# A graph layer's first 60 microseconds: weights ahead of node blocks, and node blocks moved from step -1 into steps 0 and 1

### What is the reference?

```python
# x (50000, 256) f32; src, dst (25000,) int32, dst sorted; W1 (512, 512), W2 (512, 256)
x_i, x_j = x[dst], x[src]
feat = concatenate([x_i, x_j - x_i], axis=-1)
msg = relu(feat @ W1 + b1) @ W2 + b2
agg = segment_sum(msg, dst, 50000) / (segment_sum(ones, dst, 50000) + 1e-8)
return layernorm(x + agg)           # over the 256 features, eps 1e-5, no scale or bias
```

### What was edited?

The SyncE queue loads block 0, then waits for W1 before block 1 and for W2 before blocks 2 and 3, then b2 and the tail; b2 leaves ScalarE's queue. ScalarE rounds W2 before it splits the x of group 0; VectorE does both W1 rests and the W2 rest before block 0's statistics and the first splits. The splits of the second half of group 0 come before the root of block 1. Blocks 3 to 6 leave step -1: step 0 has blocks 3 to 9, step 1 blocks 10 to 14, and the other 82 go evenly over steps 2 to 19. In step 0 TensorE runs each quarter of layer 1 ahead of the transposes of group 1. The tail's statistics and its root move from before step -1 to behind step 0.

```diff
-FIRST_BLOCKS = 7
+EARLY_BLOCKS = (3, 10, 15)
 def blocks_before(u):
-    return FIRST_BLOCKS + (BLOCKS - FIRST_BLOCKS) * u // FILL_STEPS
+    if u < 2:
+        return EARLY_BLOCKS[u]
+    return EARLY_BLOCKS[2] + (BLOCKS - EARLY_BLOCKS[2]) * (u - 2) // (FILL_STEPS - 2)
 ...
             if u < 0:                                     # step_blocks
-                return [(b, b % SLOTS, b // SLOTS) for b in range(AHEAD, FIRST_BLOCKS)]
+                return []
 ...                                                       # SyncE
-            for b in range(SLOTS - 1):
-                load_block((b, b, 0))
-            sp.dma_start(tail, ...).then_inc(tail_in, 16)
+            load_block((0, 0, 0))
+            sp.wait_ge(w1_in, 16)
+            load_block((1, 1, 0))
             sp.wait_ge(same_ready, 1)
             sp.dma_start(same_dram..., same_bf[:, :]).then_inc(same_out, 16)
+            sp.wait_ge(w2_in, 16)
+            for b in range(2, SLOTS - 1):
+                load_block((b, b, 0))
+            sp.dma_start(b2_row[:, :], b2.partition_broadcast(P)).then_inc(b2_in, 16)
+            sp.dma_start(tail, ...).then_inc(tail_in, 16)
 ...                                                       # ScalarE
-            act.dma_start(b2_row[:, :], b2.partition_broadcast(P)).then_inc(b2_in, 16)
 ...
             def normalise_tail():
+                act.wait_ge(tail_var, 1)
+                nc.scalar.activation(t_std...).then_inc(tail_root, 1)
                 act.wait_ge(tail_ready, 1)
 ...
+            act.wait_ge(w2_in, 16)
+            nc.scalar.activation(w2_hi[:, :, :], w2_raw, ACT.Copy).then_inc(w_hi, 1)
             split_x(0, 0, 0)
             split_x(0, 0, 1)
-            act.wait_ge(w2_in, 16)
-            nc.scalar.activation(w2_hi[:, :, :], w2_raw, ACT.Copy).then_inc(w_hi, 1)
             root((0, 0, 0))
             normalise_rows((0, 0, 0))
-            root((1, 1, 0))
             split_x(0, 0, 2)
             split_x(0, 0, 3)
+            root((1, 1, 0))
             normalise_rows((1, 1, 0))
-            act.wait_ge(tail_var, 1)
-            nc.scalar.activation(t_std...).then_inc(tail_root, 1)
 ...                                                       # TensorE, step
                 for c in range(HC):
+                    if u == 0:
+                        layer1(u, par, c)
                     if live(u + 1) and c % 2 == 0:
                         turn_x(u + 1, 1 - par, c)
                         turn_x(u + 1, 1 - par, c + 1)
                     if u < 0 and c == 1:
                         turn_table(3, deg_row)
-                    if live(u):
+                    if live(u) and u > 0:
                         layer1(u, par, c)
 ...                                                       # VectorE: the order after the carries
+            w1_lo[:, 2:4]; w1_lo[:, 0:2]; columns(2, put); w2_lo
+            block_stats(0); split_x(0, 0, 0); split_x(0, 0, 1); block_scale(0)
+            carry, deg_row; block_stats(1)
+            split_x(0, 0, 2); split_x(0, 0, 3); block_scale(1); block_stats(2)
-            columns(2, put); w1_lo[:, 2:4]; carry, deg_row; block_stats(0); w1_lo[:, 0:2]
-            split_x(0, 0, 0); split_x(0, 0, 1); w2_lo; block_scale(0); block_stats(1)
-            split_x(0, 0, 2); split_x(0, 0, 3); block_scale(1); block_stats(2)
-            <statistics, reciprocal and shift of the tail>
+            def tail_scale():
+                <statistics, reciprocal and shift of the tail>
 ...
             def finish_degrees():                         # after step 0
+                tail_scale()
                 columns(3, inv_deg[:, :, :]).then_inc(cols_ready, 1)
```

More of the change, by code:

```diff
@@ L274, in _ @@
                          dst[FULL * EROW - 1:EDGES].rearrange("(q e) -> q e", q=1)).then_inc(dst_in, 16)
-            for b in range(SLOTS - 1):
-                load_block((b, b, 0))
-            sp.dma_start(tail, x[BLOCKS * BLOCK:NODES, :].rearrange("(p r) f -> p r f", p=TAIL)).then_inc(tail_in, 16)
+            load_block((0, 0, 0))
+            sp.wait_ge(w1_in, 16)
+            load_block((1, 1, 0))
             sp.wait_ge(same_ready, 1)
             sp.dma_start(same_dram.rearrange("(q e) -> q e", e=EROW), same_bf[:, :]).then_inc(same_out, 16)
+            sp.wait_ge(w2_in, 16)
+            for b in range(2, SLOTS - 1):
+                load_block((b, b, 0))
+            sp.dma_start(b2_row[:, :], b2.partition_broadcast(P)).then_inc(b2_in, 16)
+            sp.dma_start(tail, x[BLOCKS * BLOCK:NODES, :].rearrange("(p r) f -> p r f", p=TAIL)).then_inc(tail_in, 16)
             for blk in ahead_blocks():
@@ L422, in normalise_tail @@
             def normalise_tail():
+                act.wait_ge(tail_var, 1)
+                nc.scalar.activation(t_std[:, :], t_stats[:, :, 2], ACT.Sqrt, bias=eps[0:TAIL, :], scale=1.0 / FEAT)\
+                    .then_inc(tail_root, 1)
                 act.wait_ge(tail_ready, 1)
@@ L463, in _ @@
             nc.scalar.activation(w1_hi[:, 0:2], w1_raw[:, 0:2], ACT.Copy).then_inc(w_hi, 1)
+            act.wait_ge(w2_in, 16)
+            nc.scalar.activation(w2_hi[:, :, :], w2_raw, ACT.Copy).then_inc(w_hi, 1)
             split_x(0, 0, 0)
             split_x(0, 0, 1)
-            act.wait_ge(w2_in, 16)
-            nc.scalar.activation(w2_hi[:, :, :], w2_raw, ACT.Copy).then_inc(w_hi, 1)
             root((0, 0, 0))
             normalise_rows((0, 0, 0))
-            root((1, 1, 0))
             split_x(0, 0, 2)
             split_x(0, 0, 3)
+            root((1, 1, 0))
             normalise_rows((1, 1, 0))
-            act.wait_ge(tail_var, 1)
-            nc.scalar.activation(t_std[:, :], t_stats[:, :, 2], ACT.Sqrt, bias=eps[0:TAIL, :], scale=1.0 / FEAT)\
-                .then_inc(tail_root, 1)
             act.wait_ge(b1_in, 16)
@@ L686, in _ @@
                                          ALU.mult, ALU.add).then_inc(carry_ready, 1)
-            columns(2, put[:, :, :]).then_inc(cols_ready, 1)
             dve.wait_ge(w_hi, 1)
@@ L690, in _ @@
                 .then_inc(w_lo, 1)
+            dve.wait_ge(w_hi, 2)
+            nc.vector.tensor_tensor(w1_lo[:, 0:2], w1_raw[:, 0:2], w1_hi[:, 0:2].bitcast(F32), ALU.subtract)\
+                .then_inc(w_lo, 1)
+            columns(2, put[:, :, :]).then_inc(cols_ready, 1)
+            dve.wait_ge(w_hi, 3)
+            nc.vector.tensor_tensor(w2_lo[:, :, :], w2_raw, w2_hi[:, :, :].bitcast(F32), ALU.subtract).then_inc(w_lo, 1)
+            block_stats((0, 0, 0))
+            split_x(0, 0, 0)
+            split_x(0, 0, 1)
+            block_scale((0, 0, 0))
             dve.wait_ge(carry_turned, 1)
@@ L694, in _ @@
                                          ALU.mult, ALU.add).then_inc(rows_ready, 1)
[L695 to L703, removed]
             block_stats((1, 1, 0))
@@ L708, in _ @@
             block_stats((2, 2, 0))
[L709 to L717, removed]
+            def tail_scale():
+                dve.wait_ge(tail_in, 16)
+                for n in range(0, NODE_ROWS, 2):
+                    last = pair_stats(t_stats[:, n:n + 2], tail[:, n:n + 2])
+                last.then_inc(tail_var, 1)
+                dve.wait_ge(tail_root, 1)
+                nc.vector.reciprocal(t_rstd[:, :], t_std[:, :]).then_inc(tail_chain, 1)
+                dve.wait_ge(tail_chain, 1)
+                nc.vector.scalar_tensor_tensor(out=t_shift[:, :], in0=t_stats[:, :, 1], scalar=-1.0, in1=t_rstd[:, :],
+                                               op0=ALU.mult, op1=ALU.mult).then_inc(tail_ready, 1)
             def add_residual(s, par):
```

### What did one profiled run look like?

One profiled execution on the slowest core, in us unless ns is written; L12 is line 12 of the kernel. 1 busy time (PEld: TensorE's weight loads), 2 busy tenths in 40 slices (PEclk: granted clock), 3 DMA queues, 4 the chain that ended last, 5 costly groups with the idle time before them and its releaser, 6 DMA issues.

```text
span 1007.2 us, 14153 instructions
## 1 busy us (share of the span) xinstructions
PE 945.7 (94%) x4715; PEld 790.4 (78%) x4715; DVE 720.0 (71%) x1339; ACT 630.5 (63%) x1235; POOL 698.4 (69%) x711
## 2 busy tenths in 40 slices
PE   2599999999999999999999999999999999999991
PEld 1478888888888888878888888888888888888891
DVE  5669999999989989875666566565566656556553
ACT  3777777787788788665565555555555555555551
POOL 6557667666666666467777777777777777777743
PEclk9799999999999999999999999999999999999995
DMA  7998999889889989722223223323323332333311
GB/s 237 307 321 298 313 312 310 315 304 311 318 300 322 321 296 318 258 81 73 78 77 88 87 88 93 96 92 94 101 93 95 99 102 92 99 104 100 99 57 42
DMA packets 65557, 181.04 MB, mean 180 GB/s; under 512 B 14245, under 2 KB 22074, under 8 KB 65484
## 3 DMA queue, kind: packets, MB, share of 16 engines
q1 hardware_dynamic: 35416, 108.99, 30.7%
q0 software_dynamic: 28224, 69.34, 22.5%
q10 hardware_dynamic: 1844, 1.81, 0.6%
HBM read 110.91 MB, written 76.94 MB: 187 GB/s over the span
## 4 chain that ended last, share of the span: by engine, by line
PE 77%; issue 6%; DMA 5%; POOL 4%; ACT 4%; DVE 3%; POOLq 0%; ACTq 0%; SPq 0%; DVEq 0%
PE l L552 15%; PE l L548 15%; PE l L550 15%; PE turn L538 8%; PE l L564 7%; PE l L562 7%; PE l L563 7%; DMA xj<-in_x_dram,take 4%; PE l L580 3%; POOL out_dram L345 2%; POOL xj L338 1%; ACT l L438 1%; POOL xi L338 1%; ACT hold L457 1%; DVE n_stats L652 1%
## 5 line engine op out<-in xcount | busy, mean ns | idle before, releaser
L548 PE MATMUL l<-xt_hi,w_hi 128*128 128x512 f32 (+1 forms) x784 | 315.1, 402 | 0.0
L552 PE MATMUL l<-xt_hi,w_lo 128*128 128x512 f32 (+1 forms) x784 | 306.6, 391 | 0.0
L550 PE MATMUL l<-xt_lo,w_hi 128*128 128x512 f32 (+1 forms) x784 | 306.0, 390 | 0.0
L437 ACT ACTIVATE h_hi<-l,b_col 128x512 fp32r<-128x512 f32 x196 | 134.5, 686 | 262.3 <-PE l L552 261.7
L730 DVE TENSOR_TENSOR h_lo<-l,h_hi 128x512 fp32r<-128x512 f32 x196 | 135.3, 690 | 194.1 <-ACT l L438 194.1
L345 POOL DMA_INDIRECT out_dram<-hold,put x196 | 210.1, 1072 | 74.7 <-issue 57.3
L338 POOL DMA_INDIRECT xi<-in_x_dram,take x196 | 190.9, 974 | 76.6 <-issue 47.2
L338 POOL DMA_INDIRECT xj<-in_x_dram,take x196 | 196.6, 1003 | 53.8 <-issue 46.3
L418 ACT ACTIVATE node<-node,n_shift,n_rstd 128x256 f32<-128x256 f32 x294 | 155.1, 594 | 46.8 <-DVE n_shift L666 46.6
L552 PEld LDWEIGHTS l<-xt_hi,w_lo 128*128 128x128 f32 x784 | 147.9, 189 | 31.3
L671 DVE TENSOR_TENSOR xt_lo<-turn,xt_hi 128x512 fp32r<-128x512 f32 x196 | 133.4, 681 | 52.5 <-ACT xt_hi L432 52.1
(11 more groups left out here) (76 smaller groups left out, 874.7 us busy)
## 6 DMA issues: line engine op xcount, KB each, us to landing
node<-in_x_dram SPq DMA_DIRECT2D x97, 512.0 KB, 6.0
out_dram<-node SPq DMA_DIRECT2D x97, 512.0 KB, 4.8
same<-same_dram SPq DMA_DIRECT2D x49, 128.0 KB, 3.3
xi<-in_x_dram,take POOLq DMA_INDIRECT x196, 2.9
xj<-in_x_dram,take POOLq DMA_INDIRECT x196, 3.4
out_dram<-hold,put POOLq DMA_INDIRECT x196, 2.4
hold<-in_L_gnn_W_dram ACTq DMA_DIRECT2D x1, 1024.0 KB, 11.1
hold<-in_L_gnn_W_dram ACTq DMA_DIRECT2D x1, 512.0 KB, 15.5
```

What stands on the lines that cost most here:

```text
L548: nc.tensor.matmul(l1[:, c % 2, cut], w1_hi[:, k, cols], xt_hi[:, par, k, cut], start=(k == 0), stop=False)
L550: nc.tensor.matmul(l1[:, c % 2, cut], w1_hi[:, k, cols], xt_lo[:, par, k, cut], start=False, stop=False)
L552: last = nc.tensor.matmul(l1[:, c % 2, cut], w1_lo[:, k, cols], xt_hi[:, par, k, cut], start=False, stop=(k == KC - 1))
```

### How long did it take before?

| | |
|---|---|
| median of three runs | 1008.93 us (1007.52 to 1009.77) |
| profiled execution: its own time, its span | 1009.0 us, 1007.2 us |
| PE busy | 945.7 us, 94% of the span |
| DVE, ACT, POOL busy | 720.0, 630.5, 698.4 us |
| DMA moved | 181.04 MB, mean 180 GB/s |
| chain that ended last | PE 77%, issue 6%, DMA 5%, POOL 4%, ACT 4%, DVE 3% |

### What happened to the run time?

Slower: a run takes 0.52% more time than it did.

The changed kernel took 1014.62 us (median of 8 runs, 1012.38 to 1016.22) against 1009.08 us before (median of 8, 1007.52 to 1009.88): ratio 1.0052, 95% interval 1.0041 to 1.0064, so 5.3 us slower (4.1 to 6.5) where 4.2 us faster was forecast. The execution in the trace took 1012.77 us with a span of 1011.0 us.

What follows compares the result with a forecast made beforehand. TensorE was taken as the bound once under way, so only the beginning counted: -3.0 - 3.2 + 2.0, about -4.2 us at the gate into step 1, giving 1004.7 us, range 1000.5 to 1009.0.

Steps and rivals of the forecast that it cites:

- The frame: From 60 us TensorE is busy without a gap, so a microsecond saved before the steady state should reach the end whole.
- the three terms at the gate: At the gate into step 1: earlier layer 1 -3.0 us, one block fewer -3.2, tail's statistics +2.0; sum about -4.2 us.
- layer 1 starts about 5 us earlier, 3 us of it reach the gate: Beginning: weights first, xi landing sooner, blocks 2 and 3 held back; about 5 us earlier, 3 us let reach the gate.
- one block fewer before the gate, 3.2 us: Before the gate: blocks 0 to 9, not 0 to 10; 1.05 MB less at 323 GB/s, about 3.2 us saved.
- the way to a slower kernel: Step 0: seven blocks' loads hold VectorE and so TensorE; gate some 5 us later, near 1014 us; chance of slower 0.14.
- the tail costs about 2 us at the gate: Tail's statistics, root and reciprocal move to right before the inv_deg columns at the gate: about 2 us lost.
- the rest of the fill has room for one block more: Fill after the gate: 82 blocks in 18 steps where it had 81; the 0.89 DMA share has room.

### Why was the prediction wrong?

The forecast was 1004.7 us with a range to 1009.0 us; measured were 1014.62 us. The frame held: TensorE is the bound from 60 us on, and what happens at the gate into step 1, where TensorE waits for VectorE's inverse degrees, goes nearly whole to the end. In the trace the gate came 2.20 us later, the first ReLU of a step, which ScalarE does behind TensorE's layer 1, was 2.2 us later at every step up to the tenth, and the last step 3.80 us. Two of the three terms at the gate failed, the gains of 3.0 and 3.2 us, and one cost behind it was put at nothing.

**The main cause.** Two parts of the change make it slower, and neither gains anything that pays for it. The node blocks moved from step -1 into steps 0 and 1 cost 2.5 us alone (ratio 1.0025 with only this done to the kernel before), and taking the move out of the changed kernel gave back 3.2 of 5.3 us. The statistics of the tail (the rows of x that the blocks leave over), put ahead of the inverse degrees, cost 2.8 us (1.0020 with them there, 0.9992 with them back ahead of step 0, blocks in the old place in both; with the blocks moved, 1.0052 and 1.0033, with intervals that overlap). With both undone, the new order of the beginning (weights ahead of the blocks on the wire, W2 rounded ahead of x, layer 1 ahead of the next group's transposes) left the time as it was: 1008.71 us, ratio 0.9992 (0.9983 to 1.0001). In the trace of the changed kernel the loss is 1.93 us for the tail at the gate, 0.26 us for the blocks there, and 1.71 us in the fill, the first 20 steps, at two pairs of steps with five blocks each. Moved alone, the blocks cost the same 1.7 us at the pairs and 0.8 us at the beginning: the gate was 0.23 us earlier, but TensorE then had half its clock for 5.57 us instead of 3.41.

**Forecast: layer 1 starts about 5 us earlier, 3 us of it reach the gate.** Wrong: it started at 28.79 us against 28.76, and no trace with the new order has it earlier (28.79 to 29.96). W1 and W2 did land earlier, 6.6 and 7.6 us after their issue instead of 11.1 and 15.5, and W2's rounding left the path. But ScalarE still loaded a table and normalised block 0 between the two halves of x, so that this stretch shrank by 0.77 us only, and x_i was transposed from 19.46 us and not from 17.95. VectorE's weight subtractions, pulled ahead, now ran beside the x_i gathers, and two gather issues took 2.03 and 2.48 us where they had taken 0.96 and 0.95. With the order of the beginning alone it can be told what this costs: the issue of the fourth gather started at 11.06 us against 10.97, took 2.49 us against 0.95, and x_i followed 6.07 us behind its end against 6.03, so the slow issue is nearly all of the 1.66 us that x_i was late there. In the changed kernel's own trace the first gather was 1.00 us later besides (8.04 us against 7.04), and x_i followed only 3.72 us behind the last issue. With the order of the beginning alone the gate came at 57.77 us against 57.74: this term was 0, not 3.

**Forecast: one block fewer before the gate, 3.2 us.** Wrong: with only the block move done to the kernel before, the gate came 0.2 us earlier. The term priced a block by bandwidth, but what set the time was the order in which one engine works. ScalarE's step 0 begins with the split of group 1 (rounding its x) and the ReLU of layer 1, and the blocks came behind them. Timeline of ScalarE in the changed kernel:

```profile
34.14 0.60 ACT L441 ACTIVATE xt_hi<-turn 128x512 fp32r<-128x512 f32 x1 [3.10 <-PE turn L544]
...
34.83 0.68 ACT L446 ACTIVATE h_hi<-l,b_col 128x512 fp32r<-128x512 f32 x1
...
35.97 2.08 ACT L424 ACTIVATE node<-node,n_shift,n_rstd 128x256 f32<-128x256 f32 x4
```

The statistics of block 2 were ready at 30.2 us, yet ScalarE stood idle for 3.10 us and normalised block 2 at 35.97 us; before it had done so at 31.38. The Trainium skill's page "PSUM — Partial Sum Buffer" ("Engine vs sequencer instructions") says that the queues of ScalarE, VectorE and GpSimd are strictly first in, first out, and this wait agrees with that. From there the delay ran through the slots: block 4 was stored at 43.71 us instead of 37.92, block 9 was loaded into the slot freed by it, and its statistics ended at 57.6 us, 0.26 us later than those of block 10 had ended before (57.36 us). The prediction named this path as the way to a slower kernel: VectorE waiting for the loads of the moved blocks, with the gate some 5 us later, near 1014 us. VectorE did wait 1.53 us for the load of block 9, and on this path the gain of one block fewer was lost; but it moved the gate by 0.26 us beyond that, and not by 5. That its 1014 us lies near the measured time is luck.

**Forecast: the tail costs about 2 us at the gate.** Right: 1.93 us in the changed kernel, from the end of the last block's statistics to the inverse degrees. With the blocks in their old place it came out by another split: the gate was 1.32 us later with the tail ahead of it, as VectorE reached the last block's statistics 0.64 us earlier, and 1.07 us came on top, as TensorE, after 4.20 us of idle time instead of 2.24, had half its clock until 64.73 us instead of 62.51.

**Forecast: the rest of the fill has room for one block more.** Wrong, and a term that was put at nothing. The DMA share does have room (0.89 to 0.92), but with 82 blocks on 18 steps two pairs of five-block steps follow each other, and VectorE is then late with the rests of x (what rounding leaves of x, which TensorE multiplies too): 0.82 and 0.89 us, 1.7 us in all. The two steps of delay are in all four traces with the pairs and in none of the three changed kernels without.

**What is not in the trace.** The traced execution accounts for 3.8 us: 2.2 at the gate, 1.7 at the pairs, 0.1 back at the end. The median of the runs is 1.85 us higher than that execution, and where this sits was not seen. Other traces show what can differ: in one with the same program up to the gate, layer 1 started 1.2 us later and the gate came at 61.97 us; TensorE had half its clock behind the gate for 4.68 to 5.64 us in four of them, against 3.46 us here; and two had half clock again at the end of the fill, of whose 1.6 us some 0.6 us stayed. The mean granted clock of those two was 0.982, and so it was in the two slowest executions of this kernel (1015.50 and 1016.22 us), against 0.984 or 0.985 in the others; this is a hint and no more.

### What carries over to other kernels?

Work moved from an empty stretch into a busy one gets the place in the queue of the engine that does it: price it by what stands ahead of it there (here a split and a ReLU that wait for 12 matmuls), not by the bytes that it saves. Before anything is put in front of an instruction, look who waits for that instruction; a copy of 0.35 us that opens TensorE's step is the wrong place to append a chain of 2 us. And when items are spread over steps by integer division, write the counts down: two full steps in a row cost 0.8 to 0.9 us each time here, though the mean rose from 4.50 to only 4.56.

### What was not expected of the hardware?

The issue of a gather by GpSimd took 0.94 to 1.21 us where no VectorE subtraction or addition with both inputs in SBUF ran beside it, and beside one up to 1.73 us in the kernel before and 2.48 us in the kernel after; all eight traces show this. And the granted clock of TensorE turns small shifts of an idle stretch into different costs. With gates at 57.74 and 57.77 us, after 2.25 and 2.24 us of idle time, it had half its clock for 3.41 us behind the gate; with a gate at 57.51 us, after 5.74 us, it had it for 5.57 us, and that kernel, though first through the gate, was 0.81 us behind at step 2. More idle time did not always mean more: after 12.17 us, in the changed kernel, it was 3.46 us.
